# Four graph layers on 16 graphs: the first loads reordered over two queues, the first layer's weight preparation split over two engines, the first adjacency's parts moved

## The diff under test

The first x is loaded first, then the weights of the first layer, then the first adjacency, then the rest; the biases of the first layer and its one number `ab` are issued by ScalarE's queue. One semaphore for twelve loads becomes four. The old `weights0` falls into three parts: `dots0` (constants, the dot products of Wv with aw, `w_si`) behind `var0` of tile 3, `weights0` (the halves of Wk) and `bias0` (`e_const`, `bias0`) behind `norm0` of tile 3. The high halves of Wk are now copied by ScalarE ahead of everything else on that engine, the low halves stay on VectorE. For the first graph, `turn_adj`, `adj_copy` and `deg` move behind `g_bias` of tile 3, where `weights1` runs too. All other graphs keep their order.

```diff
--- before.py
+++ after.py
@@ -85,12 +85,19 @@
 """
 
 
+K0_AT = (2 * D, 0, D)
+
+
 WEIGHTS_TURNED = 4 * DC + 2 * DC
-ONCE = {("norm0", 3): [("weights0", 0)], ("g_bias", 3): [("weights1", 0)]}
+ONCE = {("var0", 3): [("dots0", 0)], ("norm0", 3): [("weights0", 0), ("bias0", 0)], ("g_bias", 3): [("weights1", 0)]}
 for _i in range(NT):
     _n = range(WEIGHTS_TURNED * _i // NT, WEIGHTS_TURNED * (_i + 1) // NT)
     ONCE["hop2", _i] = [("w_turn", n) for n in _n] + [("w_high", n) for n in _n] + [("w_low", n) for n in _n]
 ONCE["hop2", NT - 1] += [("bias_mul", 0), ("bias_sum", 0)]
+
+
+
+LATER = ("turn_adj", "adj_copy", "deg")
 
 
 def build_sequence():
@@ -100,10 +107,14 @@
     for t in range(steps):
         for name, i, lag in tokens:
             g = t - lag
+            if g == 0 and name in LATER:
+                continue
             if 0 <= g < B:
                 sequence.append((name, i, g))
                 if g == 0:
                     sequence += [(n, k, 0) for n, k in ONCE.get((name, i), [])]
+                if g == 0 and (name, i) == ("g_bias", NT - 1):
+                    sequence += [(n, k, 0) for k in range(NT) for n in LATER]
     return sequence
 
 
@@ -256,7 +267,11 @@
         s_x_in = sem("s_x_in")
         s_adj_in = [sem(f"s_adj_in{i}") for i in range(2)]
         s_stored = [sem(f"s_stored{i}") for i in range(2)]
-        s_raw = sem("s_raw")
+        s_raw_v = sem("s_raw_v")
+        s_raw_k = sem("s_raw_k")
+        s_raw_b = sem("s_raw_b")
+        s_raw_w1 = sem("s_raw_w1")
+        s_k_high = sem("s_k_high")
         s_raw_late = sem("s_raw_late")
         s_clear = sem("s_clear")
         s_ident = sem("s_ident")
@@ -264,7 +279,6 @@
         s_eps = sem("s_eps")
         s_dmax = sem("s_dmax")
         s_prep = sem("s_prep")
-        RAW_LOADS = 6 + 2 * K0
         RAW_LOADS_LATE = 9
 
         def rounds(g):
@@ -293,40 +307,35 @@
             adj_v = adj_in.rearrange("b (t p) n -> b p t n", p=P)
             out_v = out.rearrange("b (t p) d -> b p t d", p=P)
 
-            def weights():
-                with nc.allow_non_contiguous_dma(reason="small vectors, once"):
-                    for dst, src in (
-                        (raw_v0, Wv0.rearrange("(c p) n -> p c n", p=P)),
-                        (raw_aw, aw0.rearrange("n o -> o n").to_broadcast([P, 2 * D])),
-                        (raw_w1, w1.rearrange("(c p) n -> p c n", p=P)),
-                        (raw_a1, rows(a1, D)),
-                        (raw_bv0, rows(bv0, D)),
-                        (raw_ab, rows(ab0, 1)),
-                    ):
-                        sp.dma_start(dst, src).then_inc(s_raw, 16)
-                    for n in range(K0):
-                        sp.dma_start(raw_k0[:, n, :, :], Wk0[n].rearrange("(c p) n -> p c n", p=P)).then_inc(s_raw, 16)
-                        sp.dma_start(raw_bk0[:, n, :], bk0[n:n + 1, :].to_broadcast([P, D])).then_inc(s_raw, 16)
-                    for dst, src in (
-                        (raw_qkvo[:, 0, :, :], Wq.rearrange("(c p) n -> p c n", p=P)),
-                        (raw_qkvo[:, 1, :, :], Wk.rearrange("(c p) n -> p c n", p=P)),
-                        (raw_qkvo[:, 2, :, :], Wv.rearrange("(c p) n -> p c n", p=P)),
-                        (raw_qkvo[:, 3, :, :], Wo.rearrange("(c p) n -> p c n", p=P)),
-                        (raw_w3, W3.rearrange("(c p) n -> p c n", p=P)),
-                        (bias_o[:, :], rows(bo, D)),
-                        (bias_qk[:, 0, :], bq.rearrange("(c p) -> p c", p=P)),
-                        (bias_qk[:, 1, :], bk.rearrange("(c p) -> p c", p=P)),
-                        (raw_bv, bv.rearrange("(c p) -> p c", p=P)),
-                    ):
-                        sp.dma_start(dst, src).then_inc(s_raw_late, 16)
+            with nc.allow_non_contiguous_dma(reason="small vectors, once"):
+                sp.dma_start(x_raw[:, :, :], x_v[0]).then_inc(s_x_in, 16)
+                sp.dma_start(raw_v0, Wv0.rearrange("(c p) n -> p c n", p=P)).then_inc(s_raw_v, 16)
+                sp.dma_start(raw_aw, aw0.rearrange("n o -> o n").to_broadcast([P, 2 * D])).then_inc(s_raw_v, 16)
+                for n in (1, 2, 0):
+                    sp.dma_start(raw_k0[:, n, :, :], Wk0[n].rearrange("(c p) n -> p c n", p=P)).then_inc(s_raw_k, 16)
+                sp.dma_start(adj[0][:, :, :], adj_v[0]).then_inc(s_adj_in[0], 16)
+                sp.dma_start(raw_w1, w1.rearrange("(c p) n -> p c n", p=P)).then_inc(s_raw_w1, 16)
+                sp.dma_start(raw_a1, rows(a1, D)).then_inc(s_raw_w1, 16)
+                for dst, src in (
+                    (raw_qkvo[:, 0, :, :], Wq.rearrange("(c p) n -> p c n", p=P)),
+                    (raw_qkvo[:, 1, :, :], Wk.rearrange("(c p) n -> p c n", p=P)),
+                    (raw_qkvo[:, 2, :, :], Wv.rearrange("(c p) n -> p c n", p=P)),
+                    (raw_qkvo[:, 3, :, :], Wo.rearrange("(c p) n -> p c n", p=P)),
+                    (raw_w3, W3.rearrange("(c p) n -> p c n", p=P)),
+                    (bias_o[:, :], rows(bo, D)),
+                    (bias_qk[:, 0, :], bq.rearrange("(c p) -> p c", p=P)),
+                    (bias_qk[:, 1, :], bk.rearrange("(c p) -> p c", p=P)),
+                    (raw_bv, bv.rearrange("(c p) -> p c", p=P)),
+                ):
+                    sp.dma_start(dst, src).then_inc(s_raw_late, 16)
 
             for name, i, g in SEQUENCE:
                 par = g % 2
+                if name in ("load_x", "load_adj") and g == 0:
+                    continue
                 if name == "load_x":
                     sp.wait_ge(done["x2"], at("x2", NT - 1, g - 1))
                     sp.dma_start(x_raw[:, :, :], x_v[g]).then_inc(s_x_in, 16)
-                    if g == 0:
-                        weights()
                 elif name == "load_adj":
                     sp.wait_ge(done["mask"], at("mask", TILES - 1, g - 2))
                     sp.wait_ge(done["turn_adj"], at("turn_adj", NT - 1, g - 2))
@@ -515,6 +524,15 @@
 
         @block.scalar
         def _(act):
+            for n in range(K0):
+                act.dma_start(raw_bk0[:, n, :], bk0[n:n + 1, :].to_broadcast([P, D])).then_inc(s_raw_b, 16)
+            act.dma_start(raw_bv0, bv0.rearrange("(o n) -> o n", o=1).to_broadcast([P, D])).then_inc(s_raw_b, 16)
+            with nc.allow_non_contiguous_dma(reason="one number, once"):
+                act.dma_start(raw_ab, ab0.rearrange("(o n) -> o n", o=1).to_broadcast([P, 1])).then_inc(s_raw_b, 16)
+            act.wait_ge(s_raw_k, 16 * K0)
+            for n in (1, 2, 0):
+                for c in range(DC):
+                    act.copy(wg[0][:, c, K0_AT[n]:K0_AT[n] + D], raw_k0[:, n, c, :]).then_inc(s_k_high, 1)
             for part in SEQUENCE:
                 name, i, g = part
                 par = g % 2
@@ -853,16 +871,34 @@
                     dve.wait_ge(done["mix3"], at("mix3", i, g))
                     dve.scalar_tensor_tensor(out=x[par][:, i, :], in0=z[:, i, 0:D], scalar=0.0, in1=x[par][:, i, :],
                                              op0=ALU.max, op1=ALU.add).then_inc(done["x3"], 1)
-                elif name == "weights0":
-                    dve.wait_ge(s_raw, 16 * RAW_LOADS)
+                elif name == "dots0":
                     dve.memset(one_block, 1.0).then_inc(s_prep, mark())
                     dve.memset(gg[:, :, 2 * D:2 * D + 1], 1.0).then_inc(s_prep, mark())
                     for a in range(2):
                         dve.memset(wg[a][:, :, WG - 1:WG].bitcast(F32), 0.0).then_inc(s_prep, mark())
                         dve.memset(wy[a][:, :, D + 1:D + 2].bitcast(F32), 0.0).then_inc(s_prep, mark())
+                    dve.wait_ge(s_raw_v, 32)
                     for c in range(DC):
                         dot(col[:, 0, c:c + 1], raw_v0[:, c, :], raw_aw[:, 0:D])
                         dot(col[:, 1, c:c + 1], raw_v0[:, c, :], raw_aw[:, D:2 * D])
+                    dve.tensor_copy(wg[0][:, :, 3 * D:3 * D + 1], col[:, 0, :].rearrange("p (c o) -> p c o", o=1))\
+                        .then_inc(s_prep, mark())
+                    dve.wait_ge(s_prep, prepared[0])
+                    dve.tensor_tensor(wg[1][:, :, 3 * D:3 * D + 1], col[:, 0, :].rearrange("p (c o) -> p c o", o=1),
+                                      wg[0][:, :, 3 * D:3 * D + 1].bitcast(F32), ALU.subtract).then_inc(done["dots0"], 1)
+                    split_blocks(w_si, 1)
+                elif name == "weights0":
+                    for nth, n in enumerate((1, 2, 0)):
+                        dve.wait_ge(s_k_high, DC * (nth + 1))
+                        for c in range(DC):
+                            mine = slice(K0_AT[n], K0_AT[n] + D)
+                            dve.tensor_tensor(wg[1][:, c, mine], raw_k0[:, n, c, :], wg[0][:, c, mine].bitcast(F32),
+                                              ALU.subtract).then_inc(s_prep, mark())
+                    dve.wait_ge(s_prep, prepared[0])
+                    dve.wait_ge(done["dots0"], 1)
```

(13 more changed lines are left out.)

## The program it belongs to

```python
def layernorm_relu(x): return maximum((x - mean) / sqrt(var + 1e-5), 0)

# x: (16, 512, 256), adj: (16, 512, 512), all float32
def L0(X, A, Wv, bv, aw, ab, Wk, bk):                  # three hops
    Xw = X @ Wv + bv
    sj, si = Xw @ aw[:256, 0], Xw @ aw[256:, 0]
    e = leaky_relu(sj[:, None, :] + si[:, :, None] + ab[0], 0.2)
    alpha = A * exp(e)
    T = alpha / (alpha.sum(-1, keepdims=True) + 1e-12)
    out, Xk = 0, X
    for k in range(3):
        out = out + Xk @ Wk[k] + bk[k]
        Xk = T @ Xk
    return relu(out)

def L1(x, A, w, a):
    s = (x @ w) @ a
    S = tanh((s[..., :, None] + s[..., None, :]) / 8) * 8
    S = exp(where(S >= 0, S, 0.1 * S)) * A
    S = S / S.sum(-1, keepdims=True) * A.sum(-1, keepdims=True)
    return S @ x @ w

def L2(x, A, Wq, bq, Wk, bk, Wv, bv, Wo, bo):          # 8 heads of 32
    q, k, v = (heads(x @ W.T + b) for W, b in ((Wq, bq), (Wk, bk), (Wv, bv)))
    attn = softmax(q @ k.T * 32 ** -0.5 * (A + A))
    return concat(attn @ v) @ Wo.T + bo

def L3(x, A, W):                                       # W: (256, 512)
    agg = A @ x / maximum(A.sum(-1, keepdims=True), 1e-6)
    return relu(concat([x, agg]) @ W.T)

for layer in (L0, L1, L2, L3):
    x = x + layer(layernorm_relu(x), adj, ...)
```

## Baseline

| what | value |
|---|---|
| time, median of 3 runs | 1647.44 us (1647.42 to 1647.61) |
| the profiled execution's own time | 1649.34 us |
| its span in the profile | 1647.5 us |
| TensorE matmul, busy | 1576.8 us, 96% of the span |
| VectorE, busy | 1132.5 us, 69% |
| ScalarE, busy | 1023.7 us, 62% |
| GpSimd, busy | 701.9 us, 43% |
| chain that ended last: TensorE's share | 87% |
| TensorE busy in the first of 40 slices (41 us each) | 40 to 50% |
| DMA busy in the first slice | 40 to 50%, 159 GB/s |

### Its profile

How to read it: one execution, slowest core, us unless ns; L and a number is a source line. 1 busy time by engine, 2 the same in 40 slices (tenths; PEclk the granted TensorE clock), 3 DMA queues, 4 the chain that set the end, 5 groups by cost and what they waited for, 6 DMA issues and landing times.

```text
span 1647.5 us, 31562 instructions
## 1 busy us (share of the span) xinstructions
PE 1576.8 (96%) x10716; PEld 1230.8 (75%) x10716; DVE 1132.5 (69%) x3659; ACT 1023.7 (62%) x2381; POOL 701.9 (43%) x1607
## 2 busy tenths in 40 slices
PE   4799999999999999999999999999999999999987
PEld 3677878777787877878777787877878777787855
DVE  5576857768586676857768586676857768586663
ACT  2276593856748476593856748476583856648473
POOL 0055352544525355352544525355352534525362
PEclk9899999999999999999999999999999999999999
DMA  4000010000000000010000000000010000000000
GB/s 159 1 14 27 14 40 14 14 27 27 27 13 14 26 27 26 14 40 14 14 27 26 27 14 14 27 27 27 14 39 14 14 27 26 27 14 14 1 14 13
DMA packets 30190, 39.51 MB, mean 24 GB/s; under 512 B 2000, under 2 KB 21456, under 8 KB 30032
## 3 DMA queue, kind: packets, MB, share of 16 engines
q1 hardware_dynamic: 30032, 37.49, 6.9%
HBM read 29.10 MB, written 8.39 MB: 23 GB/s over the span
## 4 chain that ended last, share of the span: by engine, by line
PE 87%; DVE 5%; POOL 3%; ACT 2%; issue 2%; DMA 1%; SPq 0%; ACTq 0%; DVEq 0%; POOLq 0%
PE bank L385 27%; PE bank L365 24%; PE bank L467 14%; PE bank L478 7%; PE bank L460 6%; PE bank L489 4%; PE bank L398 3%; POOL rstd L649 2%; DVE ht L737 1%; POOL var_eps L645 1%; ACT ht L538 1%; PE bank L420 1%; DMA probs_t<-in_L_gnn_bk_dram 1%; ACT probs_t L608 0%; DVE g L775 0%
## 5 line engine op out<-in xcount | busy, mean ns | idle before, releaser
L664 POOL TENSOR_SCALAR scores<-scores,inverse 128x512 f32<-128x512 f32 x512 | 359.6, 708 | 165.6 <-DVE inverse L831 163.8
L826 DVE CUSTOM_DVE_ANT_0 scores<-bank,adj 128x512 f32<-128x512 f32 x512 | 334.1, 683 | 87.0 <-PE bank L460 85.7
L596 ACT ACTIVATE scores<-scores,minus_peak 128x512 f32<-128x512 f32 x512 | 369.4, 727 | 29.0 <-POOL minus_peak L659 28.9
L608 ACT COPY probs_t<-bank 128x512 f32<-128x512 f32 x512 | 280.4, 596 | 61.6 <-PE bank L467 61.5
L645 POOL TENSOR_SCALAR var_eps<-mean_var 128x1 f32<-128x1 f32 x256 | 67.0, 262 | 569.6 <-DVE mean_var L717 568.0
L467 PEld LDWEIGHTS bank<-ident,scores 128*128 128x128 f32 x2048 | 228.1, 140 | 93.4 <-issue 45.1
L467 PE MATMUL bank<-ident,scores 128*128 128x128 f32 x2048 | 277.5, 276 | 2.7 <-POOL scores L664 2.7
L385 PE MATMUL bank<-gg,alpha 128*128 128x257 f32 x1024 | 236.4, 383 | 3.3 <-DVE alpha L787 3.3
L385 PEld LDWEIGHTS bank<-gg,alpha 128*128 128x128 f32 x1024 | 190.8, 190 | 42.4 <-issue 16.7
L365 PE MATMUL bank<-wg,ht 128*128 128x258 f32 (+1 forms) x768 | 166.9, 354 | 13.5 <-DVE dmax L881 12.9
L538 ACT ACTIVATE ht<-bank 128x512 fp32r<-128x512 f32 x128 | 71.0, 593 | 173.5 <-PE bank L398 173.5
(11 more groups left out here) (110 smaller groups left out, 2456.0 us busy)
## 6 DMA issues: line engine op xcount, KB each, us to landing
adj<-in_adj_dram SPq DMA_DIRECT2D x16, 1024.0 KB, 5.2
x_raw<-in_x_dram SPq DMA_DIRECT2D x16, 512.0 KB, 3.9
out_dram<-x SPq DMA_DIRECT2D x16, 512.0 KB, 2.9
probs_t<-in_L_gnn_Wk_dram SPq DMA_DIRECT2D x4, 256.0 KB, 7.0
probs_t<-in_L_gnn_Wv_dram SPq DMA_DIRECT2D x2, 256.0 KB, 6.5
probs_t<-in_L_gnn_W_dram SPq DMA_DIRECT2D x1, 512.0 KB, 6.0
probs_t<-in_L_gnn_bk_dram SPq DMA_DIRECT2D x3, 128.0 KB, 7.5
probs_t<-in_L_gnn_aw_dram SPq DMA_DIRECT2D x1, 256.0 KB, 6.9
```

What stands on the lines that cost most here:

```text
L596: act.activation(scores[:, s, :], scores[:, s, :], ACT.Exp, bias=minus_peak[:, s:s + 1], accum_out=sums[:, s:s + 1]).then_inc(done["exp"], 1)
L608: act.copy(probs_t[:, unit % 2, head, :, half * P:(half + 1) * P], bank[b][:, :].rearrange("p (c n) -> p c n", n=P)).then_inc(done["p_copy ...
L664: pool.tensor_scalar(scores[:, s, :], scores[:, s, :], inverse[:, s:s + 1], 0.0, ALU.mult, ALU.add)\
L826: dve.tensor_tensor_reduce(scores[:, s, :], bank[b][:, :], adj[par][:, r, :], MASK_SCALE, LOWEST, ALU.mult, ALU.max, peak[:, s:s + 1]).the ...
```

## On the chip

The edit hardly moved the run time (-0.37%).

The changed kernel takes 1641.76 us (median of 7 runs, 1640.69 to 1643.67) against 1647.61 us (1647.42 to 1648.37) of the kernel before, timed beside it. The ratio is 0.9963, with a 95% interval of 0.9952 to 0.9975: faster by 5.9 us, between 4.1 and 7.9. The forecast was 1639.0 us in a range of 1635.5 to 1643.0; the direction and the range held, the gain was about two thirds of the 8.5 us expected.

A forecast was written before the change was run, and what follows sets the result against it. The prediction took the start's chain of loads and preparation, holding TensorE until 28.0 us, as the bound: about 11 us earlier, 11.1 - 2.6 = 8.5 us gained, giving 1639.0 us, range 1635.5 to 1643.0 us.

The forecast's parts named there:

- the 8.5 us expected: Start of the kernel: TensorE goes on about 11 us earlier, less 2.6 us given back behind the first bias: 11.1 - 2.6.
- when the loads are there: Start: 1.75 MiB and 0.5 MiB on two queues at 341 GB/s, 6.9 us plus 2.5, landed near 9.5 to 10 us.
- which engine is the chain: Start: loads, ScalarE's table and copies to about 13 us, VectorE's bias about 2 us, low halves of x ending near 16.9.
- ScalarE's table load: Start, on ScalarE: 1.28 us, placed behind the landing of the loads and ahead of six copies at 0.31 us.
- what is given back: Behind the first bias: TensorE's 16 transposes, 2.2 us, beside VectorE's four sums, 2.6 us; the larger counts.
- a gain at the start reaches the end: From the first aggregation on: every later graph follows in the same order, so the start's gain is kept.

## Afterwards

### Why the prediction was right in direction and its gain too large

**The main cause of the gain.** Before, VectorE waited with one semaphore for twelve loads, the last landing at 17.35 us, though its first work needs only two of them (Wv and aw). In the changed kernel the last of the twelve, a1, still lands at 17.4 us; but VectorE starts when the two are there, at 10.1 us, the first products go on at 20.1 instead of 28.0 us, and the first aggregation starts at 33.4 instead of 39.6 us. With the twelve loads joined again in one wait, and all else as changed, the kernel took 1650.15 us, 2.3 us more than the 1647.87 us of the kernel before and 8.4 us more than the changed kernel. With the waits and the preparation split, but the loads and the adjacency work as before, it took 1644.08 us, 3.8 us less; by the moment at which the second graph's x is loaded (86.28 us before, 80.35 after the change, 81.77 with the split alone), this gives 4.5 of the 5.9 us. The split of the preparation over two engines is the smaller part of that: ScalarE's copies of Wk, put back on VectorE, cost about 1.2 us at that moment.

**The loads' order and the second queue.** Under the joined wait they gave nothing, as just told. Once the waits are split and the adjacency work is moved, they are worth 2.8 us at the load of the second x (with the loads' order and queue put back the kernel took 1645.49 us, with the new ones 1641.76), since Wk then lands at 13.55 instead of 16.09 us. The load with which VectorE starts, aw, comes no earlier by them: it landed near 9.3 us before (issued at 2.37 us, 6.9 us under way) and at 10.1 us after. The Trainium skill says this of queues, "DMA: Bandwidth & Descriptors", section "Issuing engines are not separate DMA queues": loads issued from several engines run on the same 16 DMA engines and save issue time only. The trace agrees as far as it goes: the rate is 311 GB/s from 6 to 10 us with two queues, 341 before with one.

**A step that failed at little cost: when the loads are there.** The prediction added the bytes of the first loads at 341 GB/s to 2.5 us and had all of them at 9.5 to 10 us. Of these, aw landed at 10.1 us and Wk at 13.55 us. That the loads issued behind Wk take bandwidth from it is not shown to be the reason: held back until Wk had landed, they let it land at 12.91 us, and with the twelve loads joined and nothing held back it landed at 12.79. The run with the loads held back shows where the sum goes wrong. By 10.0 us, 2.15 of the 2.36 MB had moved, nearly as the sum has it; the last 0.2 MB took until 12.5 us, at 100 and then 20 GB/s, with the DMA share down to 0.06, one of 16 engines. A sum of bytes over one rate has all engines end together. Why some of them ended later was not isolated. The landing was seen at 12.91 us, 0.4 to 0.9 us behind the last data. The Trainium skill ("DMA: Bandwidth & Descriptors", section "Anatomy of one DMA — SWDGE (gpsimd) path", told there for another issue path) puts most of a transfer's fixed 2 us behind its last byte; this run shows less than that. Read from the profile, each part of Wk takes 6.9 to 8.6 us from issue to landing in the changed kernel, and the third part is only issued at 4.9 us, behind five other issues of 0.4 to 1.1 us on its queue. Little of the gain was lost by all this: VectorE was busy with other work until 14.7 us, so that Wk's late landing held nothing up, and aw's cost 0.1 to 0.6 us.

**The step that failed and cost the gain: which engine is the chain.** The prediction ran the chain through Wk and ScalarE's copies, with VectorE taking the low halves of Wk in step and then, from about 13 us on, the bias and the low halves of x. It gave VectorE's work ahead of the bias no time of its own. In fact VectorE is the chain, from the landing of aw to the end of the low halves of x: 9.9 us of its own work in a row, of which 6.6 us (dot products with `w_si`, the first layer norm, low halves of Wk) lie ahead of the bias and ended at 16.7 us. With the 2.0 us of bias work moved behind the low halves, these ended 2.0 us earlier (18.02 us); with 1.3 us of copies added, 1.4 us later. So TensorE went on at 20.1 us, not at 16.9: 3.2 us of the expected gain were never there. ScalarE's table load, 1.28 us that the prediction put behind the landing, ran at 4.86 us, ahead of it.

**The step that was too large: what is given back.** The prediction let TensorE's turns (2.2 us) and VectorE's sums of the adjacency (2.6 us) run side by side and charged the larger. TensorE is the engine without a gap there: its own turns put its next products back by 1.7 us (from 25.60 to 27.26 us), it waits only 0.36 us for VectorE at the first aggregation, and its products took 0.3 us less than before (11.3 against 11.6 us), in which the step of the clock probably has a part (last section). The way from the first product of the low halves, with which TensorE goes on, to the first aggregation grew from 11.6 to 13.35 us, by 1.7 us rather than 2.6. With the old loads, moving the adjacency work cost 1.4 us at the load of the second x.

**The sum.** 28.0 - 20.1 = 7.9 us, less 1.7 us, is 6.2 us at the first aggregation, where 11.1 - 2.6 = 8.5 us were forecast. From there the gain was carried: 5.9 us at the second x, 6.2 us at the store near 1490 us, 5.9 us in the median times. That a gain at the start reaches the end, since the order behind it is the same, was right: from the load of the second x to the store near 1490 us all eight traces took 1403.9 to 1404.2 us. That the time fell inside the range owes something to its width: the first aggregation came 2.3 us later than forecast, and the range reached 4.0 us above the forecast.

### What to carry to other kernels

Ask of each wait that joins several loads which of them its next instruction reads: reordering loads under a joined wait gave nothing here, and splitting the wait gave most of the gain with the old order. When loads are few and at the start, read their landing from the issue and the issue-to-landing time of the profile, not from bytes over a rate. And follow the chain by engine until TensorE goes on: work that the next product does not need, standing on the engine that feeds it, costs its full length, as the 2.0 us of bias work did here.

### What the runs showed of the hardware

**Products of one shape at two rates, where the clock column reads 1.00.** After the start, TensorE's products of 512 columns come in two rates, while the profile's windows give a granted clock of 1.00 for both stretches. In the changed kernel:

```profile
20.67 2.77 PE L374 MATMUL bank<-ht,w_si 128*128 128x512 f32 x6
23.23 2.53 PE L374 MATMUL bank<-wg,ht 128*128 128x258 f32 x18
...
27.26 5.80 PE L374 MATMUL bank<-wg,ht 128*128 128x512 f32 x24
```

Six take 2.77 us, 0.46 us each; 24 take 5.80 us, 0.24 us each. That is 1.1 and 2.1 columns per ns, near the levels of 1.2 and 2.4 GHz. The column does not speak against a lower level at first: the trace's list of granted-clock stretches begins only at 23.66 us, with full clock, just behind the slow six, and a window in which nothing is listed reads 1.00 too. TensorE had stood 1.7 us waiting for the low halves shortly before the slow six, and was at work without a long gap from then on. The place of the step moved from run to run. With the later loads held back the list begins at 26.28 us, and the 18 products of 258 columns took 3.52 us instead of 2.53. With the bias work moved behind the low halves, TensorE stood idle no longer between its products of the high and of the low halves; the list begins at 20.12 us, and the six products took 2.22 us:

```profile
17.14 1.74 PE L374 MATMUL bank<-wg,ht 128*128 128x258 f32 x6 [1.33 <-ACT ht L556]
18.67 2.22 PE L374 MATMUL bank<-ht,w_si 128*128 128x512 f32 x6
```

This accounts for the differences of up to 1 us at the first aggregation that the low halves do not explain: 1.0 us in the first of these two runs, 0.7 us in the second. What sets the place of the step was not isolated here.

**The end differs more than the start.** From the issue of the store near 1490 us to the issue of the last one, 154.05 us passed in the profiled execution of the kernel before and 152.70 us in that of the changed kernel, with the same work, and 152.6 to 154.4 us in the eight traces; the granted clock in windows of 20 us there lay between 0.83 and 1.00. So of two single times that differ by 2 us, most can lie there: with the later loads held back the one time was 1644.06 us, although the store near 1490 us was issued only 0.6 us later than in the changed kernel. The times of the changed kernel lie within 3.0 us of each other, half of its gain.
